# Token-less rows of a mixture stored to places of their own, and a selected layer with its experts prepared earlier and its added rows fetched in pieces

### What does this kernel compute?

```
# selected layer (L0 ffn)
shared_out = shared expert of every row
x_moe = x[index_b, index_t]
z = layernorm(silu(x_moe @ ew1) * (x_moe @ ew2)) per expert; out_all = z @ ew3
final_out = shared_out.at[index_b, index_t].set(shared_out[...]*shared_w + expert_out*expert_w)
# mixture L1 (F = 192, plus one shared expert), mixture L3 (F = 688)
scores = router(x); top two experts, weights normalised
out[token] (+)= sum over the two experts of weight * (silu(x@Wg) * (x@Wu)) @ Wd
```

### What does the change do?

In both mixtures a padded row (value 0) of lane p and block j gets the row 2 NT + 1 + 128 j + p of a longer s_y as its place (iota into spare_i, three more vector steps), and the wait of each store for the one before is replaced by one wait for the places. In the selected layer four experts (the shared one, 0, 1, 2) are prepared ahead of the copies of the rows and the other five during the first three units, S units wait only for the experts that they use, the zeros are written to s_extra after the stores of the rows, and the added rows are fetched in five groups with a semaphore each.

```diff
--- before.py
+++ after.py
@@ -365,6 +365,9 @@
         lane = sc.sb("lane", [RN, P])
         value = sc.sb("value", [P, BLOCKS])
         late = sc.sb("late", [P, BLOCKS])
+        spare_i = sc.sb("spare_i", [P, BLOCKS], I32)
+        spare = sc.sb("spare", [P, BLOCKS])
+        slots = sc.sb("slots", [P, BLOCKS])
         top1 = sc.sb("top1", [RN, RT])
         top2 = sc.sb("top2", [RN, RT])
         top_rank = sc.sb("top_rank", [RN, RT])
@@ -420,6 +423,7 @@
         placed = sc.sem("placed")
         routed = sc.sem("routed")
         routes_ready = sc.sem("routes_ready")
+        slots_ready = sc.sem("slots_ready")
         x_landed = [sc.sem(f"x_landed{b}") for b in range(X_RING)]
         xt_turned = sc.sem("xt_turned")
         xt_ready = sc.sem("xt_ready")
@@ -669,6 +673,7 @@
             nc.gpsimd.iota(edge_i[:], [[P, BLOCKS + 1]], 0, 0).then_inc(iota_done, 1)
             nc.gpsimd.iota(tok_i[:], [[NT, 2], [1, RT]], 1, RT).then_inc(iota_done, 1)
             nc.gpsimd.iota(lane_i[:], [[1, P]], 0, 0).then_inc(iota_done, 1)
+            nc.gpsimd.iota(spare_i[:], [[P, BLOCKS]], 2 * NT + 1, 1).then_inc(iota_done, 1)
 
             def hidden(q):
                 pool.wait_ge(u_copied, q + 1)
@@ -694,8 +699,8 @@
                 if j + X_RING < BLOCKS:
                     fetch(j + X_RING)
                 pool.wait_ge(y_copied, n_shared + j + 1)
-                if j > 0:
-                    pool.wait_ge(y_stored[(j - 1) % RING], 16 * ((j - 1) // RING + 1))
+                if j == 0:
+                    pool.wait_ge(slots_ready, 1)
                 nc.gpsimd.indirect_dma_start(dram["s_y"], bass.IndirectOffsetOnAxis(
                     ap=routes.slot[:, j:j + 1], axis=0), y[j % RING][:], None).then_inc(y_stored[j % RING], 16)
             for i, (lo, hi) in enumerate(tails):
@@ -841,10 +846,11 @@
             eb = bias[0:RN, :].rearrange("p (a e) -> p a e", a=1).to_broadcast([RN, RT, NE])
             if kind == "L1":
                 v.tensor_tensor(lg[:], raw, by_token, ALU.mult).then_inc(act_in, 1)
-                dve.wait_ge(iota_done, 3)
+                dve.wait_ge(iota_done, 4)
                 v.tensor_copy(edge[:], edge_i[:])
                 v.tensor_copy(lane[:], lane_i[:])
                 v.tensor_copy(tok[:], tok_i[:])
+                v.tensor_copy(spare[:], spare_i[:])
                 dve.wait_ge(act_done, 1)
                 chain.step(v.tensor_tensor(chosen[:], score[:], eb, ALU.add))
             else:
@@ -929,11 +936,14 @@
 
             dve.wait_ge(routed, 1)
             chain.step(v.tensor_copy(value[:], ps[:, S_BANK, 0:M]))
-            v.tensor_copy(routes.slot[:], value[:])
+            chain.step(v.tensor_scalar(slots[:], value[:], 0.0, None, ALU.is_equal))
+            chain.step(v.tensor_tensor(spare[:], spare[:], slots[:], ALU.mult))
+            chain.step(v.tensor_tensor(slots[:], spare[:], value[:], ALU.add))
             v.tensor_copy(routes.gate[:], ps[:, S_BANK, M:2 * M])
             chain.step(v.tensor_scalar(late[:], value[:], float(NT + 1), float(-NT), ALU.is_ge, ALU.mult))
             chain.step(v.scalar_tensor_tensor(value[:], value[:], -1.0, late[:], ALU.add, ALU.add))
             v.tensor_scalar(routes.token[:], value[:], 0.0, None, ALU.max).then_inc(routes_ready, 1)
+            v.tensor_copy(routes.slot[:], slots[:]).then_inc(slots_ready, 1)
 
             def hidden(q, c):
                 dve.wait_ge(silu_done, q * NC + c + 1)
@@ -1099,7 +1109,8 @@
     TB = 512 // RN
     groups = [(t, min(t + TB, RT)) for t in range(0, RT, TB)]
     ends = [u for u in range(NU) if units[u][0] == "D" or units[u][2] == THIRDS - 1]
-    prepared = [list(range(0, 3)), list(range(3, 6)), list(range(6, NE))]
+    early = [NE, 0, 1, 2]
+    prepared = [[3, 4], [5, 6], [7]]
     of_end = {u: n for n, u in enumerate(ends)}
 
     with ExitStack() as ctx:
@@ -1167,7 +1178,7 @@
         y_done = sc.sem("y_done")
         y_took = sc.sem("y_took")
         scattered = sc.sem("scattered")
-        fetched = sc.sem("fetched")
+        fetched = [sc.sem(f"fetched{i}") for i in range(len(groups))]
         extra_turned = sc.sem("extra_turned")
         extra_added = sc.sem("extra_added")
         ln = LayerNorm(sc, "ln", g.h, g.xn, g.avg, g.ident, g.eps5, ps)
@@ -1197,10 +1208,6 @@
             for a, b in loads:
                 sp.dma_start(a, b).then_inc(landed, 16)
             w.sync(sp)
-            sp.wait_ge(zeroed, 1)
-            blank = dram["s_extra"][0:NT, :].rearrange("(p t) d -> p t d", t=RT)
-            for lo, hi in LANES:
-                sp.dma_start(blank[lo:hi], zero[lo:hi].to_broadcast([hi - lo, RT, D])).then_inc(blanked, 16)
             view = dram["s_rows"].rearrange("(t p) d -> p t d", p=RN)
             for n in range(2):
                 sp.wait_ge(rows_copied, half * (n + 1))
@@ -1208,11 +1215,17 @@
                     sp.dma_start(view[lo:hi, half * n:half * (n + 1), :],
                                  rows[lo:hi, half * n:half * (n + 1), :]).then_inc(stored, 16)
             sp.wait_ge(stored, 64)
+            sp.wait_ge(zeroed, 1)
+            blank = dram["s_extra"][0:NT, :].rearrange("(p t) d -> p t d", t=RT)
+            for lo, hi in LANES:
+                sp.dma_start(blank[lo:hi], zero[lo:hi].to_broadcast([hi - lo, RT, D])).then_inc(blanked, 16)
             sp.wait_ge(scattered, 16 * SEL_T)
             back = dram["s_extra"][0:NT, :].rearrange("(t p) d -> p t d", p=RN)
-            for lo, hi in LANES:
-                sp.dma_start(rows[lo:hi], back[lo:hi]).then_inc(fetched, 16)
-            sp.wait_ge(fetched, 32)
+            for i, (t0, t1) in enumerate(groups):
+                for lo, hi in LANES:
+                    sp.dma_start(rows[lo:hi, t0:t1, :], back[lo:hi, t0:t1, :]).then_inc(fetched[i], 16)
+            for i in range(len(groups)):
+                sp.wait_ge(fetched[i], 32)
 
         @block.tensor
         def _(pe):
@@ -1260,7 +1273,10 @@
 
             def up(u):
                 kind, t, q = units[u]
-                pe.wait_ge(w.low_done, 1 if u < FIRST_S else NE + 1)
+                if u < FIRST_S:
+                    pe.wait_ge(w.low_done, len(early))
+                else:
+                    pe.wait_ge(w.low_done, min(3 * (q or 0) + 4, NE + 1) if kind == "S" else NE + 1)
                 if u >= 2:
                     pe.wait_ge(hid_done, u - 1)
                 for n, (o, wt) in enumerate(((h1(u), w.w1), (h2(u), w.w2))):
@@ -1330,8 +1346,8 @@
                 if 0 <= i - TURN < NU:
                     turn(i - TURN)
             pe.wait_ge(hid_done, NU)
-            pe.wait_ge(fetched, 32)
             for i, (lo, hi) in enumerate(groups):
+                pe.wait_ge(fetched[i], 32)
                 if i >= 3:
                     pe.wait_ge(extra_added, (i - 2) * KD)
                 for t in range(lo, hi):
@@ -1344,10 +1360,10 @@
         def _(act):
             ac = nc.scalar
             ln.scalar(nc, act)
+            w.scalar(act, early)
             for t in range(RT):
                 act.wait_ge(rows_turned, t + 1)
                 ac.copy(rows[:, t, :], ps[0:RN, t % 3, 0:D]).then_inc(rows_copied, 1)
-            w.scalar(act, [NE])
 
             def silu(u):
                 act.wait_ge(up_done, u + 1)
@@ -1440,7 +1456,7 @@
             chain.step(v.tensor_scalar(target[:], target[:], float(NT), None, ALU.min))
             chain.step(v.tensor_copy(row[:], target[:]))
             ln.vector(nc, dve)
-            w.vector(dve, [NE], 0)
+            w.vector(dve, early, 0)
             w.take_column(dve, ps[:, 5])
 
             def hidden(u):
@@ -1516,7 +1532,7 @@
                 if 0 <= i - OUT < NU:
                     take_out(i - OUT)
                 if i < FIRST_S:
-                    w.vector(dve, prepared[i], 1 + 3 * i if i < 2 else 7)
+                    w.vector(dve, prepared[i], len(early) + 2 * i)
                 if i == FIRST_S + 1:
                     scale(FIRST_S)
                 if i < NU and i != FIRST_S:
@@ -4251,7 +4267,7 @@
 def program(nc, dram, out):
     dram["s_rows"] = nc.dram_tensor("s_rows", (NT, D), F32).ap()
     dram["s_extra"] = nc.dram_tensor("s_extra", (NT + 1, D), F32).ap()
-    dram["s_y"] = nc.dram_tensor("s_y", (2 * NT + 1, D), F32).ap()
+    dram["s_y"] = nc.dram_tensor("s_y", (2 * NT + 1 + BLOCKS * P, D), F32).ap()
     with ExitStack() as ctx:
         Scope.in_use.clear()
         g = Shared(nc, ctx, dram)
```

### What does the profiler show before the change?

How to read it: one execution, slowest core, us unless ns; L and a number is a source line. 1 busy time by engine, 2 the same in 40 slices (tenths; PEclk the granted TensorE clock), 3 DMA queues, 4 the chain that set the end, 5 groups by cost and what they waited for, 6 DMA issues and landing times. The chain is left out here.

```text
span 2964.4 us, 35684 instructions
## 1 busy us (share of the span) xinstructions
PE 2417.0 (82%) x12778; PEld 1646.5 (56%) x12778; DVE 1300.7 (44%) x2346; ACT 826.3 (28%) x1584; POOL 604.3 (20%) x742
## 2 busy tenths in 40 slices
PE   4999889577867796799888848999797887599995
PEld 3444344445545574798765535555565444466664
DVE  4777420456554473765341234545324343422222
ACT  1555421143211422433143213332232111122221
POOL 4011000423331253422015530000101000122222
PEclk7999889689887796799889958999786897599998
DMA  3000000100000303000112230000000001511113
GB/s 75 1 1 1 3 27 0 27 1 1 1 1 13 105 5 98 1 1 1 63 50 65 75 86 1 1 1 1 11 24 1 0 0 64 196 55 33 33 29 104
DMA packets 49148, 92.97 MB, mean 31 GB/s; under 512 B 18106, under 2 KB 33478, under 8 KB 47208
## 3 DMA queue, kind: packets, MB, share of 16 engines
q1 hardware_dynamic: 30016, 55.52, 5.8%
q0 software_dynamic: 15728, 26.42, 3.5%
q10 hardware_dynamic: 3256, 9.00, 1.0%
HBM read 68.13 MB, written 22.78 MB: 31 GB/s over the span
## 5 line engine op out<-in xcount | busy, mean ns | idle before, releaser
L593 PE MATMUL m_ps<-m_w,m_xt 128*128 (+1 forms) x744 | 294.0, 536 | 0.4 <-issue 0.4
L942 DVE TENSOR_TENSOR m_hid<-m_act_g,m_ps 128x229 f32<-128x229 f32 (+1 forms) x168 | 64.6, 384 | 387.9 <-ACT m_act_g L762 387.9
L627 PE MATMUL m_ps<-m_w,m_ht 114*128 (+2 forms) x744 | 182.2, 385 | 16.1 <-ACT m_y L783 15.8
L593 PEld LDWEIGHTS m_ps<-m_w,m_xt 128*128 128x128 f32 (+1 forms) x744 | 134.7, 192 | 101.9 <-issue 86.3
L3011 DVE TENSOR_REDUCE ta_mx<-ta_ps_s 128x2 f32<-128x1024 f32 x128 | 150.8, 1219 | 49.6 <-PE ta_ps_s L2854 49.5
L1734 PE MATMUL sb_ps<-sb_uh,s_abc 128*128 128x276 f32 x768 | 152.8, 296 | 5.9 <-POOL sb_ul L1840 5.9
L627 PEld LDWEIGHTS m_ps<-m_w,m_ht 114*128 114x128 f32 (+2 forms) x744 | 133.5, 190 | 38.0 <-issue 22.8
L699 POOL DMA_INDIRECT s_y<-m_y,m_slot x84 | 83.0, 988 | 331.6 <-ACT m_y L783 310.8
L2969 ACT ACTIVATE ta_pt<-ta_ps_s 128x1024 f32<-128x1024 f32 x128 | 124.6, 1023 | 67.2 <-PE ta_ps_s L2870 66.3
L1734 PEld LDWEIGHTS sb_ps<-sb_uh,s_abc 128*128 128x128 f32 x768 | 124.7, 192 | 7.2 <-POOL sb_ul L1840 3.9
L762 ACT ACTIVATE m_act_g<-m_ps 128x229 f32<-128x229 f32 (+2 forms) x186 | 65.7, 353 | 173.4 <-PE m_ps L593 173.4
(11 more groups left out here) (752 smaller groups left out, 5282.5 us busy)
## 6 DMA issues: line engine op xcount, KB each, us to landing
m_w<-in_m_w SPq DMA_DIRECT2D x8, 2144.0 KB, 9.1
m_w<-in_m_w SPq DMA_DIRECT2D x1, 5120.0 KB, 17.7
f_w<-in_f_w SPq DMA_DIRECT2D x27, 128.0 KB
tx_w<-in_L_txt_w SPq DMA_DIRECT2D x2, 1024.0 KB, 6.0
s_extra<-f_zero SPq DMA_DIRECT2D x1, 2016.0 KB
s_rows<-f_rows SPq DMA_DIRECT2D x2, 1008.0 KB
f_rows<-s_extra SPq DMA_DIRECT2D x1, 2016.0 KB
s_rows<-m_rows ACTq DMA_DIRECT2D x6, 336.0 KB
```

The costliest lines, as they stand in the source:

```text
L593: mm = nc.tensor.matmul(ps[0:n, u_bank(q, c), 0:2 * (f1 - f0)], xt[q % 2][:, k, 0:n], both[:, :, k, f0:f1], start=(k == 0), stop=(k == KD ...
L627: mm = nc.tensor.matmul(ps[0:n, Y_BANK, 0:D], ht[q % 2][0:FT[f], f, 0:n], of[0:FT[f], f * D:(f + 1) * D], start=(f == 0), stop=(f == NF - 1))
L942: v.tensor_tensor(hid[q % 2][:, f0:f1], act_g[q % len(act_g)][:, f0:f1], ps[:, u_bank(q, c), f1 - f0:2 * (f1 - f0)], ALU.mult).then_inc(hi ...
```

### How fast was the old version?

| | |
|---|---|
| time, median of 3 | 2958.31 us (2955.45 to 2960.87) |
| the profiled execution, its own time | 2966.25 us |
| span of its trace | 2964.4 us |
| PE busy | 2417.0 us, 82% |
| DVE busy | 1300.7 us, 44% |
| ACT busy | 826.3 us, 28% |
| POOL busy | 604.3 us, 20% |
| mean granted TensorE clock | 0.863 |

### What did the forecast say?

The largest term was the first mixture, where GpSimd waits for each store to land before the next. Savings of 33 (mixture), 4 (experts) and 5 us (fetch) sum to 42 us, so 2916 us, range 2904 to 2932 us.

### What happened to the run time?

The edit saved 1.5% of the run time.

| | before | after |
|---|---|---|
| time, median of 4 | 2957.13 us (2955.45 to 2960.87) | 2912.77 us (2907.10 to 2919.28) |
| ratio, 95% interval | | 0.9849 [0.9823, 0.9875] |
| the profiled execution, its own time | 2966.25 us | 2909.42 us |
| span of its trace | 2964.4 us | 2907.6 us |
| PE busy | 2417.0 us | 2404.0 us |

The kernel is 44.4 us faster. The two profiled executions lie 56.8 us apart, 12.4 us more than the medians, so a stage's difference between these two traces can be larger than what the change is worth there.

The account below looks back on a forecast made before the run.

Parts of the forecast that it names:

- A store's wait for the one before sets the pace of 3.46 us a block; without it TensorE and GpSimd allow 2.65 us, 33 us saved: First mixture: with no store waiting for another, blocks fall from 3.46 to 2.65 us, saving 41 times 0.8 us, 33 us.
- TensorE would then be the limit, GpSimd just under it: First mixture without the wait: TensorE's up-projections follow each other in 2.60 us; GpSimd needs about 2.55 us a block.
- The new places cost little: Routing: the three small vector steps added for padded rows' own places cost under 1 us.
- The last mixture gains only the wait of its last store: Last mixture: TensorE sets 8.09 us a block; about 1 us net, set against the added vector steps.
- Earlier experts save 4 us: Selected layer: five experts instead of eight prepared in ScalarE's chain before the first selected unit, 3 us; start 1 us earlier.
- Fetching the added rows in five pieces saves 5 us: End of the selected layer: most of TensorE's 6.28 us of turns lie under the transfer, 5 us saved.
- The strongest way to the other side: overlapping stores and gathers contend: First mixture: blocks take as long as before; late selected-layer weights delay row copies; nothing gained, about 2965 us; slower 0.02.

### Why was the prediction right?

It said 2916 us, 42 us less, in 2904 to 2932 us; measured were 2912.8 us, 44.4 us less. The main cause is the one that it named: in the first mixture GpSimd no longer waits for each store to land before it issues the next. With the mixtures' part alone the kernel fell by 38.1 us (2964.1 to 2926.1 us). With that wait put back and everything else kept it took 2947.2 us, only 16.9 us less than the kernel before beside it, where the whole change gained 44.4 us: the wait is worth 27.5 us, and in the trace the stores take 28.0 us more.

That the sum comes so near is in part luck. The wait itself was put at 33 us and is worth 28 us. That the stretch of stores still became 31 to 37 us shorter comes from the addresses, which were put at nothing, and from late landings whose cause is open. The experts brought less than was said and the pieces more.

- *A store's wait for the one before sets the pace of 3.46 us a block; without it TensorE and GpSimd allow 2.65 us, 33 us saved.* Right in kind. Both numbers were a little high. The pace with the wait is 3.20 us for most blocks (0.99 us to issue and 2.2 us until the landing releases the next); 3.46 us was one execution's average with some late landings. With only the selected layer changed it was 3.32 us, and with the wait put back and own places kept 3.24 us. Without the wait most stores are 2.60 us apart, 2.56 us on average, and it is 104.8 us from first to last. That is 28 us less than with the wait and own places, 31 us less than with only the selected layer changed, 37 us less than in the profile before.
- *TensorE would then be the limit, GpSimd just under it.* Right: GpSimd's wait before a store is 0.33 us, of which 0.30 us is its usual gap, and TensorE is busy 102.8 of 104.9 us.
- *The new places cost little.* Right: from the value to the token 1.69 us instead of 1.08 us in the last mixture, 0.6 us each. They also bring something that the prediction did not name: with padded rows that all go to row 0, the last four stores landed later, 2.4 us together; with own places and the wait kept, the whole stretch of stores took 132.8 us, with row 0 136.0 and 141.8 us.
- *The last mixture gains only the wait of its last store.* Right: from the end of ScalarE's last scaling to the landing it was 4.5 us and is 2.7 us. Where blocks are 8.09 us apart, the wait had been over in time; only the last stores come closer together. The last two before the change, and the last one after it:

```profile
2926.54 0.97 POOL L699 DMA_INDIRECT s_y<-m_y,m_slot  x1 [2.90 <-ACT m_y L783]
2931.00 0.97 POOL L699 DMA_INDIRECT s_y<-m_y,m_slot  x1 [3.49 <-DMA s_y<-m_y,m_slot]
...
2875.75 0.97 POOL L704 DMA_INDIRECT s_y<-m_y,m_slot  x1 [2.65 <-ACT m_y L788]
```

- *Earlier experts save 4 us.* A little less, 3.1 to 3.2 us, read between the end of the turns of the rows and the first up-projection of selected rows. The start gained 1.1 us, the chain of the first units 2.1 us instead of 3 us. A likely reason, not tested by itself: with less to do, ScalarE in one unit waits 1.29 us for GpSimd's z, and a VectorE instruction of 0.17 us took 0.83 us beside it.
- *Fetching the added rows in five pieces saves 5 us.* More: from the issue to the last turn it was 19.0 us and is 11.9 us, and with only the fetch put back into one piece it took 19.6 us, 7.7 us more. Of these, 6.0 us are turns hidden under the transfer, where 5 us were said; the transfer of the same bytes also ended 1.7 us sooner, which was not in the sum. Where TensorE's clock stayed low to the last turn, in two other kernels with pieces, it was 13.0 and 13.1 us.
- *The strongest way to the other side: overlapping stores and gathers contend.* They did not: the stretch of stores moved 94 GB/s instead of 69, and in it no engine waited for a store or a gather. The weights of the selected layer had landed by 970.74 us, when ScalarE began with them straight after its work for the normalisation.

The Trainium skill, Perfetto Trace Analysis, section "DMA Instruction — SWDGE (GPSIMD)", says that the profiler's end of a DMA issued by GpSimd is the end of descriptor generation, not of the data's movement. The trace agrees: a store's row in the timeline is 0.99 us long, and its successor was released only 2.2 us after its end. The Trainium skill, Perfetto Trace Analysis, section "DMA Instruction — HWDGE (DVE, Sync)", says of DMAs issued from the other queues that the wait for a completed write can be "a surprisingly long delay", most of all into HBM; how much of the 2.2 us here is such a delay no run shows.

### What carries over to other kernels?

Before a wait between two DMAs is called needed, ask which rows make it so: here the padded rows, which shared one address, held back every store, and places of their own took away the wait for 0.6 us of small vector steps in each mixture. Such a wait is worth only what the stage leaves open: about 28 us in the mixture with 2.6 us of TensorE work a block, under 2 us in the one with 8.1 us. When a transfer is followed by work on its parts, fetch it in as many pieces as the work has groups, and keep preparation off the engine that lies in a unit's chain.

### What did the runs show of the hardware?

- **Stores whose padded rows all go to one address land later.** With the wait between them, the last stores of the first mixture came 3.60 to 3.87 us apart where padded rows all wrote row 0 (two kernels, the same four distances within 0.02 us), and 3.15 to 3.18 us with a row each (one kernel).
- **The same bytes came sooner in five pairs of DMAs than in one**: the last landed 10.8 to 11.2 us after the first issue in five kernels, against 12.5 to 12.8 us in three, although the issues took 4.04 us of the queue instead of 2.34 us.
- **A short VectorE instruction was held until a GpSimd one had ended.** Timeline of the changed kernel:

```profile
998.68 0.83 POOL L1431 TENSOR_TENSOR f_z<-f_hid,f_stat 122x384 f32<-122x384 f32 x1
998.70 0.83 DVE L1479 TENSOR_SCALAR f_stat<-f_stat 122x3 f32<-122x3 f32 x1
...
999.56 0.17 DVE L1480 TENSOR_SCALAR f_stat<-f_stat 122x3 int32<-122x3 int32 x1
...
1067.58 0.83 POOL L1431 TENSOR_TENSOR f_z<-f_hid,f_stat 128x384 f32<-128x384 f32 x1
1068.07 0.36 DVE L1479 TENSOR_SCALAR f_stat<-f_stat 128x3 f32<-128x3 f32 x1
```

  The same instruction (L1479) takes 0.17 us in 13 of its 18 executions, and 0.36 to 0.83 us in the five that begin well inside GpSimd's f_z, with whose end they end. The Trainium skill, SBUF — State Buffer, section "SBUF: two separate sides", describes an exclusive lock on a port pair that GpSimd shares with VectorE when VectorE runs in a mode of two ports or reads two inputs from SBUF; who starts first has the pair for the whole instruction, and the other waits. These rows agree with it; which mode the VectorE instruction ran in no row shows.
- **Gathers issued while 2 MB of zeros are being written land in 8.1 us instead of 2.9 us**, at no cost here.
- **TensorE's granted clock was 0.94 in the stretch of stores when it was idle for 30 of 142 us, and 1.00 when it was busy for 103 of 105 us.** The 36 turns of the rows took 5.48 us at a granted clock of 1.00, 6.78 us at 0.71 and 7.40 us at 0.59.
